# Expert rows in 15 tiles of 256 rows and nine of 128 rows, in place of 23 tiles of 256

### Which function is being tuned?

```python
# x: 16 sequences x 128 rows x 256; 8 experts, hidden size 512, top 2
x = layernorm(x + attention(x))
x = layernorm(x + cross_attention(x, ctx))

g = gelu(xt @ wg1 + bg1, approximate=False)
probs = softmax(g @ wg2, axis=-1)
top_vals, top_idx = top_k(probs, 2)
gates = zeros_like(probs).at[arange(n)[:, None], top_idx].set(top_vals)
h = gelu(einsum('nd,edh->enh', xt, w_in), approximate=False)
o = einsum('enh,ehd->end', h, w_out)
y = einsum('ne,end->nd', gates, o)
x = layernorm(x + y)
```

### What does the change do?

Tiles 0 to 14 keep 256 rows, and tiles 15 to 23 have 128 rows. The tile program is the same for both, cut to the rows that a tile has: a tile of 128 rows has two transposes, 24 matmuls of 128 columns for `w_in`, 12 matmuls of 256 columns for `w_out`, two Gelu instructions of 128x512 instead of four, and one scatter of results instead of two. An expert gets tiles of 256 rows while there are some, and the rest of its rows go to tiles of 128. So VectorE works out three tables: for the first three tiles, for the other tiles of 256 (`big_tiles`, with eight small instructions more than before), and for those of 128 (`small_tiles`, run after VectorE's work on tile 3). The blank rows written behind each expert are 128 rows instead of 256, from a buffer that is filled at the start, and the three memsets of a larger buffer are gone. The instructions that take gates and destinations are cut in the same way, and are left out of the diff here.

```diff
-MAXT = (2 * NB * S + NE * (TW - 1)) // TW
+UNITS = (2 * NB * S + NE * (P - 1)) // P
+SMALL = NE + (UNITS - NE) % 2
+BIG = (UNITS - SMALL) // HALVES
+MAXT = BIG + SMALL
...
+        def halves(t):
+
+            return HALVES if t < BIG else 1
+
+        def upto(t):
+
+            return HALVES * min(t, BIG) + max(t - BIG, 0)
+
+        def put_of(r, f):
+
+            return len(range(r, MAXT if f == 0 else BIG, 2))
...
-                    sp.wait_ge(s_y, 2 * (t - NX) + 2)
+                    sp.wait_ge(s_y, upto(t - NX + 1))
+                if t == BIG:
+                    sp.wait_ge(s_tables, 3)
+                n = halves(t)
                 first = sp.value_load(base[0:1, t:t + 1], min_val=0, max_val=NE * CAP)
-                sp.dma_start(TX[t % NX], rows_of(bass.ds(first, TW))).then_inc(s_tld[t % NX], 16)
+                sp.dma_start(TX[t % NX][:, 0:n, :], rows_of(bass.ds(first, n * P), n)).then_inc(s_tld[t % NX], 16)
...
-            sp.wait_ge(s_blank2, 3)
             for e in range(NE):
                 behind = sp.value_load(pad[0:1, e:e + 1], min_val=0, max_val=NE * CAP - TW)
-                sp.dma_start(rows_of(bass.ds(behind, TW)).rearrange("p f w -> p (f w)"), blank2).then_inc(s_padded, 16)
+                sp.dma_start(bkt[bass.ds(behind, P), :], blank[:]).then_inc(s_padded, 16)
...
-                for f in range(HALVES):
-                    pool.wait_ge(s_y, 2 * t + f + 1)
+                for f in range(halves(t)):
+                    pool.wait_ge(s_y, upto(t) + f + 1)
...
-                copy(TXh[t % 2], chunks(bank[6 + t % 2], KC, TW), s_tTh)
+                n = halves(t) * P
+                copy(TXh[t % 2][:, :, 0:n], chunks(bank[6 + t % 2], KC, n), s_tTh)
...
-                for g in range(2):
+                n = halves(t)
+                hc = HC // n
+                for g in range(n):
                     for dst, signal in ((HF, s_hf), (HH, s_hh)):
-                        act.activation(dst[t % 2][:, 2 * g:2 * g + 2, :], chunks(bank[2 * (t % 2) + g], 2, TW),
+                        act.activation(dst[t % 2][:, hc * g:hc * g + hc, 0:n * P], chunks(bank[2 * (t % 2) + g], hc, n * P),
...
-            def other_tiles():
+            def big_tiles():
 
                 over_steps(total[:], 0, ALU.is_gt)
+                small(dve.tensor_copy(odd[:], ntile[:]))
+                small(dve.tensor_scalar(total[:], total[:], float(P), None, ALU.subtract))
+                over_steps(total[:], 0, ALU.is_gt)
+                small(dve.tensor_tensor(odd[:], odd[:], ntile[:], ALU.add))
                 small(dve.tensor_tensor(ntile[:], ntile[:], used[:], ALU.subtract))
                 starts(FULL)
-                tables(FULL, MAXT)
+                small(dve.tensor_scalar(start[:], start[:], float(BIG), None, ALU.min))
+                small(dve.tensor_scalar(room[:], start[:], -1.0, float(BIG), ALU.mult, ALU.add))
+                small(dve.tensor_tensor(ntile[:], ntile[:], room[:], ALU.min))
+                small(dve.tensor_tensor(big[:], used[:], ntile[:], ALU.add))
+                tables(FULL, BIG)
+
+            def small_tiles():
+
+                small(dve.tensor_copy(used[:], big[:]))
+                small(dve.scalar_tensor_tensor(ntile[:], big[:], -2.0, odd[:], ALU.mult, ALU.add))
+                starts(BIG)
+                tables(BIG, MAXT)
...
-                if step == "blank":
-                    dve.memset(blank2_v[:, :, 0:RB], 0.0).then_inc(s_blank2, 1)
-                    dve.memset(blank2_v[:, :, RB:RG], -1.0).then_inc(s_blank2, 1)
-                    dve.memset(blank2_v[:, :, RG:RW], 0.0).then_inc(s_blank2, 1)
-                if step == "other":
-                    other_tiles()
+                if step == "big":
...
+                for g in range(n):
+                    part = slice(hc * g, hc * g + hc)
+                    dve.wait_ge(s_hf, upto(t) + g + 1)
+                    dve.wait_ge(s_hh, upto(t) + g + 1)
                     if t >= 2:
                         dve.wait_ge(s_dn, t - 1)
-                    dve.tensor_tensor(HL[t % 2][:, part, :], HF[t % 2][:, part, :], HH[t % 2][:, part, :], ALU.subtract)\
-                       .then_inc(s_hl, 1)
+                    dve.tensor_tensor(HL[t % 2][:, part, 0:n * P], HF[t % 2][:, part, 0:n * P], HH[t % 2][:, part, 0:n * P],
+                                      ALU.subtract).then_inc(s_hl, 1)
...
+                if t == FULL:
+                    small_tiles()
...
-                    last = split3(pe, bank[2 * (t % 2) + h // 2][:, h % 2 * TW:(h % 2 + 1) * TW],
+                    last = split3(pe, bank[2 * (t % 2) + h // hc][:, h % hc * n * P:(h % hc + 1) * n * P],
                                   lambda c: wi_h[:, c, h * P:(h + 1) * P], lambda c: wi_l[:, c, h * P:(h + 1) * P],
-                                  lambda c: TXh[t % 2][:, c, :], lambda c: TXl[t % 2][:, c, :])
+                                  lambda c: TXh[t % 2][:, c, 0:n * P], lambda c: TXl[t % 2][:, c, 0:n * P])
...
                     for i, (a, b) in enumerate(((HH, wo_h), (HH, wo_l), (HL, wo_h))):
-                        for f in range(HALVES):
+                        for f in range(n):
                             last = pe.matmul(bank[4 + t % 2][:, f * D:(f + 1) * D], a[t % 2][:, h, f * P:(f + 1) * P],
                                              b[:, h, :], start=(h == 0 and i == 0 and f == 0),
-                                             stop=(h == HC - 1 and i == 2 and f == HALVES - 1))
+                                             stop=(h == HC - 1 and i == 2 and f == n - 1))
```

More of the change, by code:

```diff
@@ L178, in decoder_layer @@
         blank = sb("blank", [P, RW])
-        blank2 = scratch[:, 2048:2048 + HALVES * RW]
-        blank2_v = blank2.rearrange("p (f w) -> p f w", f=HALVES)
         rest = sb("rest", [P, NB, NE])
@@ L190, in decoder_layer @@
         used = sb("used", [P, NE])
+        big = sb("big", [P, NE])
+        odd = sb("odd", [P, NE])
         room = sb("room", [P, NE])
@@ L201, in decoder_layer @@
         passed = free[:, 0:MAXT * (NE + 1)].rearrange("p (t e) -> p t e", e=NE + 1)
-        gate = free[:, 208:208 + 4 * MAXT].rearrange("p (t v f) -> p t v f", v=2, f=HALVES)
-        home = free[:, 304:304 + 2 * MAXT].bitcast(mybir.dt.int32).rearrange("p (t f) -> p t f", f=HALVES)
+        gate = free[:, 216:216 + 4 * MAXT].rearrange("p (t v f) -> p t v f", v=2, f=HALVES)
+        home = free[:, 312:312 + 2 * MAXT].bitcast(mybir.dt.int32).rearrange("p (t f) -> p t f", f=HALVES)
         passed0 = sb("passed0", [P, FULL, NE + 1])
@@ L277, in decoder_layer @@
         s_scat = [sem(f"s_scat{g}") for g in range(2)]
-        s_pad, s_padded, s_blank2 = sem("s_pad"), sem("s_padded"), sem("s_blank2")
+        s_pad, s_padded = sem("s_pad"), sem("s_padded")
         s_tld = [sem(f"s_tld{k}") for k in range(NX)]
@@ L347, in _, with rows_of @@
             sp.dma_start(wg2_f[:], wg2).then_inc(s_g_ld, 16)
-            def rows_of(first):
-                return bkt[first, :].rearrange("(p f) w -> p f w", f=HALVES)
+            def rows_of(first, f=HALVES):
+                return bkt[first, :].rearrange("(p f) w -> p f w", f=f)
             blanks = blank[:].unsqueeze(1).to_broadcast([P, HALVES, RW])
@@ L395, in _ @@
                 for r in range(2):
-                    sp.wait_ge(s_put[r][f], 16 * len(range(r, MAXT, 2)))
+                    sp.wait_ge(s_put[r][f], 16 * put_of(r, f))
             for g in range(NB // GT):
@@ L720, in hidden @@
                 if t >= 2:
-                    act.wait_ge(s_hl, 2 * (t - 1))
+                    act.wait_ge(s_hl, upto(t - 1))
                     act.wait_ge(s_dn, t - 1)
-                for g in range(2):
+                n = halves(t)
+                hc = HC // n
+                for g in range(n):
                     for dst, signal in ((HF, s_hf), (HH, s_hh)):
-                        act.activation(dst[t % 2][:, 2 * g:2 * g + 2, :], chunks(bank[2 * (t % 2) + g], 2, TW),
+                        act.activation(dst[t % 2][:, hc * g:hc * g + hc, 0:n * P], chunks(bank[2 * (t % 2) + g], hc, n * P),
                                        ACT.Gelu, scale=2.0 / WSCALE).then_inc(signal, 1)
@@ L737, in _ @@
                 for r in range(2):
-                    act.wait_ge(s_put[r][f], 16 * len(range(r, MAXT, 2)))
+                    act.wait_ge(s_put[r][f], 16 * put_of(r, f))
             for g in range(NB // GT):
@@ L889, in tables @@
                 small(dve.tensor_scalar(texp[:, lo:hi], texp_f[:, lo:hi], float(NE - 1), None, ALU.min))
-                small(dve.scalar_tensor_tensor(origin[:, 0:NE], start[:], -float(TW), ecap[:], ALU.mult, ALU.add))
+                rows = halves(lo) * P
+                small(dve.scalar_tensor_tensor(origin[:, 0:NE], start[:], -float(rows), ecap[:], ALU.mult, ALU.add))
                 if lo:
@@ L897, in tables @@
                 small(dve.tensor_reduce(base_f[:, lo:hi], hit, AX.X, ALU.add))
```

(52 more changed lines are left out.)

### What did one profiled run look like?

The page is one execution under the profiler, slowest core; times in us unless marked ns, Lnnn a source line. Parts: engine busy times, 40 slices in busy tenths (PEclk is TensorE's granted clock), DMA queues, the critical chain, the costliest instruction groups (busy, mean ns, idle before and its releaser), DMA issues.

```text
span 462.6 us, 12453 instructions
## 1 busy us (share of the span) xinstructions
PE 372.2 (80%) x4100; PEld 302.9 (65%) x4100; DVE 308.6 (67%) x853; ACT 230.3 (50%) x537; POOL 227.3 (49%) x294
## 2 busy tenths in 40 slices
PE   2757999999999999997966563679999999999200
PEld 1546777777778777776745442459999999998200
DVE  2766898888888888886737548145555555665193
ACT  2434667666666666676534443044444444444034
POOL 7243466656665656764375463613333333333363
PEclk9998999999999999998878775769999999999855
DMA  7420012222201222210112115543333333311294
GB/s 233 152 71 7 10 63 70 71 70 72 68 11 64 69 69 71 70 40 11 47 60 93 59 70 187 185 118 91 95 94 96 96 92 99 97 47 47 99 354 149
DMA packets 24492, 41.28 MB, mean 89 GB/s; under 512 B 3632, under 2 KB 15024, under 8 KB 24432
## 3 DMA queue, kind: packets, MB, share of 16 engines
q1 hardware_dynamic: 18512, 28.06, 20.1%
q0 software_dynamic: 3744, 10.33, 6.2%
q10 hardware_dynamic: 2176, 2.10, 1.4%
HBM read 25.64 MB, written 14.83 MB: 88 GB/s over the span
## 4 chain that ended last, share of the span: by engine, by line
PE 66%; issue 7%; DVE 7%; POOL 5%; ACT 5%; another core or an unknown queue 4%; DMA 3%; SPq 0%; POOLq 0%; ACTq 0%; DVEq 0%
PE bank L305 23%; PE bank L1494 12%; PE bank L1162 10%; PE bank L1167 4%; POOL bkt L473 4%; PE bank L1404 3%; PE bank L1387 3%; PE bank L1408 2%; PE bank L1462 2%; PE bank L1300 2%; ACT rows_all L659 2%; PE bank L1288 2%; PE bank L1302 1%; DVE fst L1130 1%
## 5 line engine op out<-in xcount | busy, mean ns | idle before, releaser
L543 POOL DMA_INDIRECT parts<-QKT,rows_all x46 | 44.2, 961 | 91.7 <-DVE QKT L1098 83.9
L305 PE MATMUL bank<-QS,EW 128*128 128x256 f16 x368 | 66.3, 278 | 7.3 <-DVE XB L1072 4.2
L1081 DVE TENSOR_TENSOR R<-scratch,QV 128x512 f16<-128x512 f32 x46 | 31.8, 692 | 58.8 <-ACT scratch L725 37.7
L458 POOL TENSOR_TENSOR rstd<-veps,neghalf 128x1 f32<-128x1 f32 x48 | 39.6, 826 | 51.0 <-DVE veps L805 50.6
L1494 PE MATMUL bank<-EW,QV 128*128 x368 | 57.0, 279 | 2.5 <-DVE R L1081 2.5
L725 ACT ACTIVATE scratch<-bank 128x512 f32<-128x512 f32 x46 | 27.9, 606 | 59.9 <-PE bank L305 43.6
L305 PE MATMUL bank<-XB,EW 128*128 128x256 f16 x184 | 51.2, 278 | 1.9 <-issue 1.9
L305 PEld LDWEIGHTS bank<-QS,EW 128*128 x368 | 36.6, 100 | 13.6 <-issue 9.1
L1494 PEld LDWEIGHTS bank<-EW,QV 128*128 128x128 f16 x368 | 36.6, 100 | 8.1 <-issue 3.3
L473 POOL DMA_INDIRECT bkt<-REC,dest x32 | 32.1, 1002 | 18.3 <-DVE REC L847 10.0
L1009 DVE TENSOR_REDUCE NM<-bank 128x4 bf16<-128x512 f32 x64 | 39.5, 680 | 0.9 <-PE bank L1353 0.8
(11 more groups left out here) (227 smaller groups left out, 956.1 us busy)
## 6 DMA issues: line engine op xcount, KB each, us to landing
rows_all<-bkt SPq DMA_DIRECT2D x23, 262.0 KB, 2.8
scratch<-w_in SPq DMA_DIRECT2D x8, 512.0 KB, 3.3
scratch<-w_out SPq DMA_DIRECT2D x8, 512.0 KB
bkt<-scratch SPq DMA_DIRECT2D x8, 262.0 KB
XC<-x SPq DMA_DIRECT2D x16, 128.0 KB, 3.3
XC<-ctx SPq DMA_DIRECT2D x16, 128.0 KB, 3.3
EW<-parts SPq DMA_DIRECT2D x8, 256.0 KB, 7.2
EW<-parts ACTq DMA_DIRECT2D x8, 256.0 KB, 7.8
```

The costliest lines, as they stand in the source:

```text
L305: last = pe.matmul(dst, a(c), b(c), start=(c == 0 and i == 0), stop=(c == n - 1 and i == 2))
L458: pool.tensor_tensor(rstd[n][p][:], veps[n][p][:], neghalf[:, 0:1], ALU.pow).then_inc(s_rs[n], 1)
L543: pool.indirect_dma_start(parts, bass.IndirectOffsetOnAxis(ap=home[:, t, f:f + 1], axis=0), Y[t % 2][:, f, :], None).then_inc(s_put[t % 2] ...
L1081: dve.tensor_tensor(HL[t % 2][:, part, :], HF[t % 2][:, part, :], HH[t % 2][:, part, :], ALU.subtract)\
```

### What were the times without the change?

| | before |
|---|---|
| median time, us (3 runs: 459.48 to 462.00) | 460.75 |
| the profiled execution's own time, us | 464.32 |
| its span, us | 462.6 |
| TensorE matmul busy | 372.2 us, 80% |
| TensorE weight load busy | 302.9 us, 65% |
| VectorE busy | 308.6 us, 67% |
| ScalarE busy | 230.3 us, 50% |
| GpSimd busy | 227.3 us, 49% |
| mean granted TensorE clock | 0.912 of full speed |
| DMA traffic | 41.28 MB, mean 89 GB/s |

### What was predicted before the run?

TensorE was taken to set the tile stage's time. Terms of -19.3 us (tiles), -3 (start), -0.6 (end) and +0.5 (third table) gave -22.4 us, so 438.3 us, range 433 to 444.

### What happened to the run time?

New time over old: 0.972, so faster.

The changed kernel took 448.48 us (median of 4 runs, 446.77 to 449.95) against 461.09 us for the kernel before in the same comparison. The ratio is 0.972, with a 95% interval of 0.969 to 0.975. It is 12.6 us faster, where 22.4 us were forecast, and the time lies above the forecast range.

A forecast was written before the change was run, and what follows sets the result against it.

The forecast's parts named there:

- the price of a small tile: Tile stage, TensorE: a tile of 128 rows takes 2.9 us for its matmuls and transposes; nine take 26.1 us.
- The price of the matmuls: Tile stage: a 128-column matmul takes 0.057 us, as in the attention stage, half of 0.109; the weight load does not hold it.
- The sum of the tile stage: Tile stage: eight large tiles less save 45.4 us, nine small ones add 26.1 us; sum -19.3 us.
- The stage's start: Start of the tile stage: half the blank bytes let early tiles run sooner, though tile 3 waits for scatters; -3 us.
- The table's work on VectorE: After tile 3: the third table's 17 small instructions, about 4 us, meet 3.7 us of slack; +0.5 us.
- The end: At the kernel's end: one scatter less gives about -0.6 us.
- The other side: Small tiles wait for the chain through Gelu and VectorE, costing 5.67 us each: about 464 us; slower given 0.01.

The follow-up runs named there:

- experiment 2: Changed kernel with constant expert numbers on TensorE in the tiles of 128 rows, so no register loads or operations there: 441.07 us, ratio 0.956.
- experiment 7: Changed kernel with the same tiles reordered: eight large, then small and large in turn, two small at the end: 443.96 us, ratio 0.965.
- experiment 1: Changed kernel with the expert register loads of tiles of 128 rows moved six to nine tiles earlier, beside large tiles: 444.87 us, ratio 0.966.

### Why was the prediction right on the direction and wrong on the size?

**The main cause.** The step that failed is the price of a small tile. A tile of 128 rows was priced at 2.9 us, by the matmuls that TensorE has to run, and the work of its instruction queue was put at nothing. The tile takes 4.1 us, because its register work holds the matmuls up: 16 register operations of 46 ns stand among the 24 matmuls by w_in and 8 among the 12 by w_out, and a register load stands after the third of those by w_out. With the expert number made constant in the small tiles alone, so that these instructions are gone and the other engines' work is unchanged, each tile took 2.87 us and the kernel 441.1 us instead of 448.5. With one more register load per small tile it took 453.1 us. With constant numbers in the kernel before it took 460.8 us, no change, as a large tile of 5.68 us hides the same work.

**The price of the matmuls (right, but not the whole).** 0.057 us for a matmul of 128 columns was read in the attention stage, where the trace has no register operation beside them and the matmuls came in a burst of twelve. In the tile stage it held for about the first third of w_in only, then it was 0.083 us, although the granted clock was 1.00 throughout. With constant expert numbers (experiment 2) the small tiles kept the pace of the attention stage through all of w_in: 1.34 us for 24 matmuls, 0.056 us each.

**The sum of the tile stage.** The large tiles kept their period, so eight of them less are worth the forecast 45.4 us. From tile 4's transposes to TensorE's last matmul the profile before has 116.45 us (431.44 - 314.99) and the profile after 106.25 us (415.66 - 309.41). That is 10.2 us less; without the 0.8 us of the table's pause told below it would be 11.0, so the nine small tiles and the stage's end cost 45.4 - 11.0 = 34.4 us in place of 26.1: 8.3 us of the 9.8 us by which the forecast gain was off. With constant expert numbers in the small tiles the same stretch took 97.9 us, 18.6 us less than before; by the same working the nine tiles then cost 26.0 us, as forecast. So the whole miss of this step is the queue's work.

**The stage's start (wrong).** 3 us were counted for half as many blank rows, since ScalarE's first Gelu and TensorE paused until 301.35 us, read as just when the blank rows had landed. But 301.20 us was the end of the last write's issue; the rows landed later, as SyncE waited for them until 302.9. The pause belonged to that one execution: the unchanged kernel, profiled again, had ScalarE at work at 294.4 instead of 301.35 us, and the changed kernel with 256 blank rows put back took 448.2 us, the same as with 128. The profiled execution of the kernel before had itself taken 464.3 us, against a median of 460.8; that was in the table of the profile and should have been a warning. Two events that seem to end together in one profile are not yet cause and effect. The load of tile 3 waited last for the scatters in every other profile (7.4 us in the changed kernel, up to 8.0 us in the others), so fewer blank bytes could not bring it forward. The start also has a cost that the forecast did not name: after the 2.74 us without rows, tile 3's matmuls of 256 columns started 0.21 us apart for some 3 us instead of 0.11 (granted clock 0.72 from 300 to 306 us, 1.00 after it), and its period was 7.40 instead of 5.68 us, in both kernels when the pause is absent.

**The table's work on VectorE (right).** The 17 small instructions of the third table, about 4 us after tile 3, were set against 3.7 us of slack, 0.5 us. The period there was 6.46 instead of 5.68 us, 0.8 us. With the order of small and large tiles mixed the period was still 6.47; with the same order and the table moved to where VectorE had stood idle for 3.67 us (up to 296.49 us in experiment 7) it was 5.67.

**The end (right in sign).** 0.6 us were counted for one scatter less. From the last matmul to the first sum of the two results it was 8.74 us before (440.18 - 431.44) and 7.53 us after (423.19 - 415.66): 1.2 us.

**The other side (rightly given little).** The chain through Gelu and VectorE was named as the way to a slower kernel. It did not set the period of the small tiles: with the register work gone the period fell to 2.87 us with the chain unchanged, so ScalarE and VectorE fit under it, as forecast (1.47 and 2.05 us busy per period in experiment 2). Only the very last tile, which has none behind it, waited 0.52 us for VectorE in its w_out. It was the rival that was looked for, and the queue was not.

**What stays open.** The tile stage and the end account for 11.4 us of the measured 12.6; the rest is within what the start of the stage differs by from run to run (tile 4's transposes between 309.4 and 312.6 us without the pause). What caused the single pause was not found; in it TensorE's register operations took up to 0.71 instead of 0.05 us and SyncE's eight writes were issued over 17.25 instead of 8.95 us, so both of these queues were slow in it.

### What carries over to other kernels?

When instructions get shorter, price the queue that delivers them beside the engine that runs them: register operations and register loads that were free behind matmuls of 256 columns (5.68 us per tile with and without them) cost 1.2 us per tile behind matmuls of 128 (4.1 in place of 2.87 us). Short tiles put between long ones let the queue run ahead again (a lead of 1.6 instead of 0.1 us in a small tile's w_out): the same work in another order took 444.0 instead of 448.5 us, and with the table moved to an idle place and the loads put behind long matmuls 441.5. And before a pause in one profile is counted as a gain, compare the profiled time with the median, or take a second profile, and look whether short instructions are slow too, as the register operations were here (up to 0.71 instead of 0.05 us).

### What did the runs show of the hardware?

- A register load in TensorE's queue cost about 0.65 us where the lead was 0.1 us: the next matmul started 0.65 us after the one before (391.80 to 392.45) where 0.11 is usual, and one more load per tile made the tiles 0.65 us longer.
- The lead went over several tiles: with the loads moved ahead (experiment 1) the periods were 2.87, 3.07, 3.40 and then 3.5 us. So about 3.5 us is an estimate, from these periods, of what the queue needs for one small tile with 36 weight loads, 36 matmuls, two transposes and 24 register operations.
- Eight writes of 262 KB each were issued within 8.96 us, and eight of 131 KB within 9.16 us, each behind the load of its address (a TENSOR_LOAD of 0.44 us after the change, median). One landed 3.0 and 2.3 us after its issue (medians). So half the bytes did not shorten the issue.
